# The gate inputs of an LSTM, laid out by gate part instead of by token, in a kernel for eight cores

## The chip, the cores and the metric

The kernel runs on all 8 cores of one Trainium2 chip, as two dies of four cores. The metric is the device time in microseconds (us) of the slowest core. The profile is one execution, read on its slowest core, core 0.

## What is computed

The whole program is four layers of a conditioned network with experts, for 4 sequences of 512 tokens and width 256. Two cores share a sequence. The part that this document is about is the second layer's LSTM, which runs over the 512 tokens of a sequence and is computed in full by each core:

```python
x_proj = jnp.einsum('ntd,df->ntf', x, Wx) + b
def step(carry, xp_t):
    prev_h, prev_c = carry
    h_bar = xp_t + prev_h @ Wh
    i = jax.nn.sigmoid(h_bar[:, 0:Hdim])
    f = jax.nn.sigmoid(h_bar[:, Hdim:2 * Hdim])
    o = jax.nn.sigmoid(h_bar[:, 2 * Hdim:3 * Hdim])
    g = jnp.tanh(h_bar[:, 3 * Hdim:4 * Hdim])
    next_c = f * prev_c + i * g
    next_h = o * jnp.tanh(next_c)
    return ((next_h, next_c), next_h)
_, hs = jax.lax.scan(step, (h0, c0), xs)
```

Before it stands a first layer (a rank-8 adapted product and eight small experts, two kept for each token); behind it the experts of layers two to four, which use the LSTM's output token by token. `x_proj` holds 4 x 256 values for each token. They are the gate inputs.

## The kernel before, in words

**Number format.** A product is made of 16-bit parts: each operand is kept as a high and a low half in fp16, and a product of two is the sum of three products of halves. So the gate inputs too are two fp16 values each.

**The gate inputs.** The tile `XP` has 128 partitions and 512 x 16 fp16 elements on each. The 1024 gate values of a token are 8 gate parts of 128 values; a part lies across the partitions. In the kernel before, the 16 columns of a token (8 parts, each high and low) stand side by side, and the next token follows: element `t * 16 + 2 * pos + v`.

**Who writes them.** The first layer runs over four tiles of 128 tokens (`first(("tile", i), ...)`). A tile ends with stage `xp`, once for each of the eight gate parts: TensorE multiplies (L1339, six products of halves), ScalarE writes the high half with a bias out of PSUM into `XP` (L643), VectorE reads the PSUM bank and that high half and writes the low half (L980), which frees the bank. There are three such banks. Tile 0 does this for its first 32 tokens only, before the LSTM begins; the other 96 tokens are stage `xq`, spread over four slots of tile 1. Tiles 1 to 3 do one `xp` in each of eight slots.

**Who reads them.** In step t of the LSTM, TensorE begins with three seed products (L1398): the identity `IDH` times 6, 6 and 4 columns of `XP` puts the gate inputs of token t into the banks LGA, LGB and LGO. Then it adds the 48 products with the recurrent weights (L1385, L1390), of 1 or 2 columns each. VectorE sums the pairs (L857), ScalarE takes tanh (L606, L608), VectorE makes the cell (L862), ScalarE its tanh (L611), VectorE the new state H (L870, L871, L873), and the next step needs H.

**The order of the work.** It is written out by hand. Each engine runs an LSTM step and then what the plan (`PLAN`) puts into the slot behind it; `slot()` issues the next step. A slot in the tables is thus one LSTM step, and all engines keep the same order of slots. All other work, the experts of layers two to four included, lies in the slots of the 512 steps; only the last window's tail lies behind them. An engine works its queue in order, so a VectorE operation of a slot stands ahead of VectorE's sums of the next step.

The 54 us before the first step load and split weights; from some 240 us on DMA brings in the expert weights, and the two halves are written back to memory; later windows read them again.

Of the kernel before, what the change touches and what calls it, by code (L numbers as in the profile page):

```python
# [18 lines left out]
T = 512  # L19
# [25 lines left out]
GC = GATES // P  # L45
# [214 lines left out]
def adaln_lstm_moe(nc, a, out, split):  # L260
    with ExitStack() as ctx:
        def sb(name, shape, dt=F32):
            return ctx.enter_context(nc.sbuf_tensor(name, shape, dt))
# [31 lines left out]
        IDF, IDH, IDS = sb("IDF", [P, P]), sb("IDH", [P, P], F16), sb("IDS", [P, P], F16)  # L295
# [30 lines left out]
        XP = sb("XP", [P, T * GC * 2], F16)  # L326
# [38 lines left out]
        V, A_, PE, G = nc.vector, nc.scalar, nc.tensor, nc.gpsimd  # L365
# [34 lines left out]
        def d_at(part, stage, i=0):  # L400
            return D_AT[part, stage, i]
# [35 lines left out]
        def tokens(part, stage):  # L437
            return (0, AHEAD) if part == ("tile", 0) else (AHEAD, P) if stage == "xq" else (0, P)

        def xp_view(part, stage, pos, v):  # L440
            lo, hi = tokens(part, stage)
            at = (part[1] - (stage == "xq")) * P
            return XP[:, :].rearrange("p (t q) -> p t q", q=2 * GC)[:, at + lo:at + hi, 2 * pos + v]

        @block.sync
        def _(sp):
# [127 lines left out]
        def _(act):  # L574
# [60 lines left out]
            def first(part, n, slot):  # L635
                def tanh0(_):
                    act.wait_ge(g_diff, diffs(part, 1))
                    A_.activation(SM[0:n, 21:22], SM[0:n, 20:21], ACT.Tanh, scale=0.5).then_inc(g_tanh, 1)

                def xp(pos, stage="xp"):  # L640
                    m, (lo, hi) = GATE_AT[pos], tokens(part, stage)
                    act.wait_ge(d_fill, d_at(part, stage, pos) + 1)
                    A_.activation(xp_view(part, stage, pos, 0), dbank(part, stage, pos)[:, 0:hi - lo], ACT.Identity,  # L643
                                  bias=LB0[:, m:m + 1]).then_inc(d_hi, 1)

                run(part, slot, {
                    "xT": lambda _: hi(part, "xT", QH[:, 0:C * n], C * n),
                    "y0T": lambda _: hi(part, "y0T", ZH[:, 0:C * n], C * n, IS),
                    "tanh0": tanh0,
                    "h0T": lambda i: hi(part, "h0T", KH[:, i * C * n:(i + 1) * C * n], C * n, i=i),  # L650
                    "x1T": lambda _: hi(part, "x1T", XH[:, 0:C * n], C * n),
                    "xp": xp,
                    "xq": lambda pos: xp(pos, "xq"),
                })
# [121 lines left out]
        def _(dve):  # L776
# [160 lines left out]
            def first(part, n, slot):  # L937
# [39 lines left out]
                def xp(pos, stage="xp"):  # L977
                    m, (at, to) = GATE_AT[pos], tokens(part, stage)
                    hi_done(part, stage, pos)
                    V.scalar_tensor_tensor(xp_view(part, stage, pos, 1), dbank(part, stage, pos)[:, 0:to - at], LB0[:, m:m + 1],  # L980
                                           xp_view(part, stage, pos, 0), ALU.add, ALU.subtract).then_inc(d_free, 1)
# [351 lines left out]
        def _(pe):  # L1333
# [37 lines left out]
            def step(t):  # L1371
                n = t + 1
                h = H16[t % 2]
                if t % P == 0 or t == AHEAD:

                    pe.wait_ge(d_free, d_at(*((("tile", 1), "xq") if t == AHEAD else (("tile", t // P), "xp")), GC - 1) + 1)

                def wh(w, c, pos):
                    m = GATE_AT[pos]
                    o = OFF["Wh_ifo"] + c * 768 + m * P if m < 6 else OFF["Wh_g"] + c * 256 + (m - 6) * P  # L1380
                    return w[:, o:o + P]

                def low(bank, at, m, c):
                    for k in range(m):
                        ins = PE.matmul(bank[:, 2 * k:2 * k + 1], wh(WL, c, at + k), h[:, 2 * c:2 * c + 1], start=False, stop=False)  # L1385
                    return ins

                def high(bank, at, m, c):
                    for k in range(m):
                        ins = PE.matmul(bank[:, 2 * k:2 * k + 2], wh(WH, c, at + k), h[:, 2 * c:2 * c + 2],  # L1390
                                        start=False, stop=c == C - 1 and k == m - 1)
                    return ins

                for (bank, at, m), read in zip(GATES3, l_gate):
                    if t:
                        pe.wait_ge(read, t)
                    o = t * 2 * GC + 2 * at
                    PE.matmul(bank[:, 0:2 * m], IDH[:, :], XP[:, o:o + 2 * m], start=True, stop=False)  # L1398

                for c in range(C):  # L1400
                    pe.wait_ge(l_hi[c], n)
                    for gates in GATES3[0:2]:
                        low(*gates, c)
                pe.wait_ge(l_lo, n)
                for gates, ready in zip(GATES3[0:2], l_pre):
                    high(*gates, 0)
                    high(*gates, 1).then_inc(ready, 1)
                for c in range(C):
                    low(*GATES3[2], c)
                high(*GATES3[2], 0)  # L1410
                high(*GATES3[2], 1).then_inc(l_pre[2], 1)
# [340 lines left out]
            pe.wait_ge(dw_lo, 1)  # L1752
            first(("tile", 0), P, none)
            slot = Slots(step, 0)
            for i in range(1, TILES):
                first(("tile", i), P, slot)
# [7 lines left out]
            for m in range(C):  # L1764
                slot()
                for c in range(C):
                    PE.matmul(AP_[0][:, NQ + m:NQ + m + 1], tmp("WhhT", P, c * D + m * P), col("condT", 1, c),
                              start=c == 0, stop=c == C - 1)
# [4 lines left out]
            for q in range(NQ):  # L1773
                for i in range(4):
                    o = i * NOWN + OWN_AT[q]
# [151 lines left out]
```

## Time and profile before

| | us |
|---|---|
| median of 3 runs | 1222.38 |
| lowest, highest | 1218.0, 1227.96 |
| profiled execution, its own time | 1233.19 |
| its span on core 0 (the slowest of 1201.7 to 1231.4) | 1231.4 |

| engine | busy us | share of the span |
|---|---|---|
| TensorE (PE) | 1069.4 | 87% |
| TensorE's weight loads (PEld) | 907.1 | 74% |
| VectorE (DVE) | 884.5 | 72% |
| ScalarE (ACT) | 577.5 | 47% |
| GpSimd (POOL) | 11.1 | 1% |

The times of the engines overlap. No engine is full over the whole span: in some stretches the loop from state to state sets the pace, in others TensorE's queue. TensorE's granted clock is 0.50 of full speed, its lower level of 1.2 GHz, in every stretch from 59 us to 1128 us. The first LSTM step begins at 58.2 us, and the last seed product is at 1128 us.

### The profile page before, as it was taken

What the parts mean: (1) busy time and instruction counts of PE and PEld (TensorE: products, weight loads), DVE (VectorE), ACT (ScalarE), POOL (GpSimd) and SP (SyncE); (2) the same over time, 40 slices, a digit from 0 to 9 for tenths busy, and PEclk for the clock granted to TensorE, in tenths of its full rate; (3) what the DMA queues carried; (4) which work ended last, traced back from release to release, by engine and by line L of the source; (5) the groups of instructions that cost most, each with busy time, mean ns of one, the idle gap of its engine ahead of it and who ended that gap; (6) DMA issues with size and microseconds to landing.
All of it is one profiled execution on the core that took longest, in us unless ns stands there. A gap on an engine that the chain in (4) does not pass through costs nothing.

```text
span 1231.4 us, 56196 instructions; the slowest of 8 cores (1201.7 to 1231.4 us)
## 1 busy us (share of the span) xinstructions
PE 1069.4 (87%) x22268; PEld 907.1 (74%) x22268; DVE 884.5 (72%) x6982; ACT 577.5 (47%) x3189; POOL 11.1 (1%) x26
## 2 busy tenths in 40 slices
PE   6599888998867888888999999998999998998865
PEld 2377777776644555557999999897899897877854
DVE  1677777777767777777777777777877677787345
ACT  2345445444545555554555555333556553334631
POOL 1000000000000000000000000000000000000000
PEclk9655555555555555555555555555555555555788
DMA  9400000001499979977232323101134442110740
GB/s 270 136 3 3 3 3 3 3 3 43 116 255 245 255 230 261 267 230 248 82 111 101 140 107 138 43 31 71 38 108 172 144 162 84 71 71 2 249 167 3
DMA packets 39733, 143.88 MB, mean 117 GB/s; under 512 B 4440, under 2 KB 5096, under 8 KB 31021
## 3 DMA queue, kind: packets, MB, share of 16 engines
q1 hardware_dynamic: 39197, 139.63, 35.9%
q8 instruction: 175, 2.87, 1.0%
q14 instruction: 89, 0.73, 0.2%
q0 software_dynamic: 272, 0.66, 0.2%
HBM read 114.84 MB, written 25.43 MB: 114 GB/s over the span
## 4 chain that ended last, share of the span: by engine, by line
PE 53%; DVE 17%; issue 11%; DMA 10%; ACT 8%; SPq 1%; DVEq 1%; POOL 0%; POOLq 0%
PE DP L1456 12%; DMA EW<-in_factors 8%; PE AP L1456 6%; PE LGA L1385 6%; PE LGA L1390 5%; PE LGB L1390 5%; PE LGB L1385 5%; PE LGO L1390 3%; PE LGO L1385 3%; DVE H L870 3%; ACT TC L611 3%; PE AP L1361 2%; DVE XP L980 2%; ACT TG L606 2%; DVE EW L1325 2%
## 5 line engine op out<-in xcount | busy, mean ns | idle before, releaser
L606 ACT ACTIVATE TG<-LGA 128x3 f32<-128x3 f32 x512 | 88.3, 172 | 491.1 <-DVE LGA L857 490.6
L1385 PE MATMUL LGA<-H,WL 128*128 128x1 f16 x3072 | 198.8, 167 | 38.2 <-DVE H L870 32.0
L1385 PEld LDWEIGHTS LGA<-H,WL 128*128 128x128 f16 x3072 | 161.3, 105 | 54.9 <-DVE H L870 49.4
L870 DVE SCALAR_TENSOR_TENSOR H<-TOG,TC 128x1 f16<-128x1 f32 x1024 | 141.6, 162 | 83.6 <-ACT TC L611 43.2
L1385 PE MATMUL LGB<-H,WL 128*128 128x1 f16 x3072 | 194.1, 165 | 0.4 <-issue 0.4
L611 ACT ACTIVATE TC<-DC 128x1 f32<-128x1 f32 x1024 | 161.9, 199 | 15.6
L857 DVE TENSOR_REDUCE LGA<-LGA 128x3 f32<-128x6 f32 x512 | 94.0, 184 | 97.5 <-PE LGA L1390 89.0
L1390 PE MATMUL LGA<-H,WH 128*128 128x2 f16 x3072 | 159.1, 167 | 2.8 <-issue 2.7
L1385 PEld LDWEIGHTS LGB<-H,WL 128*128 128x128 f16 x3072 | 161.1, 104 | 0.5 <-issue 0.5
L1390 PE MATMUL LGB<-H,WH 128*128 128x2 f16 x3072 | 153.1, 165 | 2.7 <-issue 2.7
L1398 PEld LDWEIGHTS LGA<-XP,IDH 128*128 128x128 f16 x512 | 66.9, 131 | 115.6 <-ACT TG L606 83.3
L862 DVE SCALAR_TENSOR_TENSOR WORK<-TG 128x2 f32<-128x2 f32 x1024 | 135.1, 157 | 20.4 <-ACT TG L606 7.4
L1456 PE MATMUL AP<-QH,EW 128*128 128x115 f16 (+2 forms) x960 | 126.5, 258 | 7.0 <-issue 7.0
L1456 PE MATMUL DP<-GH,EW 128*128 128x115 f16 (+2 forms) x960 | 124.6, 256 | 6.0 <-issue 6.0
L1385 PE MATMUL LGO<-H,WL 128*128 128x1 f16 x2048 | 125.6, 165 | 1.5 <-issue 1.5
L1390 PE MATMUL LGO<-H,WH 128*128 128x2 f16 x2048 | 125.6, 165 | 0.5 <-issue 0.5
L1390 PEld LDWEIGHTS LGA<-H,WH 128*128 128x128 f16 x3072 | 121.7, 105 | 3.5 <-issue 2.9
L1398 PE MATMUL LGA<-XP,IDH 128*128 128x6 f16 x512 | 102.6, 200 | 24.8 <-ACT TG L606 20.3
L1390 PEld LDWEIGHTS LGB<-H,WH 128*128 128x128 f16 x3072 | 121.6, 104 | 3.0 <-issue 3.0
L1361 PE MATMUL AP<-EW,HD 128*8 128x256 f32 (+1 forms) x156 | 81.6, 639 | 30.4 <-DMA EW<-in_factors 28.8
L1456 PE MATMUL DP<-GL,EW 128*128 128x115 f16 (+2 forms) x480 | 103.1, 256 | 1.6 <-issue 1.6
L1456 PE MATMUL AP<-QL,EW 128*128 128x115 f16 (+2 forms) x480 | 104.4, 257 | 0.0
(283 smaller groups left out, 2654.8 us busy)
## 6 DMA issues: line engine op xcount, KB each, us to landing
EW<-split_weights SPq DMA_DIRECT2D x66, 1024.0 KB, 7.7
EW<-in_stream SPq DMA_DIRECT2D x48, 512.0 KB, 7.0
split_weights<-EW SPq DMA_DIRECT2D x48, 512.0 KB, 8.8
EW<-in_factors SPq DMA_DIRECT2D x32, 256.0 KB, 8.0
EW<-in_factors SPq DMA_DIRECT2D x8, 512.0 KB, 13.4
EW<-in_resident SPq DMA_DIRECT2D x8, 512.0 KB, 13.8
EW<-in_tmpw SPq DMA_DIRECT2D x6, 256.0 KB, 9.6
EW<-in_resident SPq DMA_DIRECT2D x2, 256.0 KB, 13.9
```

What stands on the lines that cost most here:

```text
L606: A_.activation(TG[:, 4 * c:4 * c + 3], (LGA, LGB)[c][:, 8:11], ACT.Tanh, scale=1.0 / 128).then_inc(l_gate[c], 1)
L611: A_.activation(TC[:, c:c + 1], DC[:, c:c + 1], ACT.Tanh, scale=0.5).then_inc(l_tanh[c], 1)
L857: V.tensor_reduce(bank[:, 8:8 + m], bank[:, 0:2 * m].rearrange("p (m v) -> p m v", v=2), AX.X, ALU.add).then_inc(summed, 1)
L862: V.scalar_tensor_tensor(WORK[:, 2 * c:2 * c + 2], TG[:, 4 * c:4 * c + 2], 1.0, TG[:, 4 * c + 2:4 * c + 4], ALU.add, ALU.mult, accum_out=D ...
L870: V.scalar_tensor_tensor(h16[:, c, 0:1], TOG[:, c:c + 1], 1.0, TC[:, c:c + 1], ALU.add, ALU.mult).then_inc(l_hi[c], 1)
L980: V.scalar_tensor_tensor(xp_view(part, stage, pos, 1), dbank(part, stage, pos)[:, 0:to - at], LB0[:, m:m + 1], xp_view(part, stage, pos, 0 ...
L1325: ins = V.scalar_tensor_tensor(lo_, src, gain, hi, ALU.mult, ALU.subtract)
L1361: return PE.matmul(AP_[1][0:R, at:at + w], HD[:, o:o + R], src[:, at:at + w], start=row_ == 0, stop=row_ == C * R - 1 and at + w == 512)
L1385: ins = PE.matmul(bank[:, 2 * k:2 * k + 1], wh(WL, c, at + k), h[:, 2 * c:2 * c + 1], start=False, stop=False)
L1390: ins = PE.matmul(bank[:, 2 * k:2 * k + 2], wh(WH, c, at + k), h[:, 2 * c:2 * c + 2], start=False, stop=c == C - 1 and k == m - 1)
L1398: PE.matmul(bank[:, 0:2 * m], IDH[:, :], XP[:, o:o + 2 * m], start=True, stop=False)
L1456: return PE.matmul(dst, l_, r_, start=start and j == 0, stop=stop and j == 3 * len(terms) - 1)
```

## The change

`XP` keeps its size. The element of token t, part pos and half v moves from `t * 16 + 2 * pos + v` to `(2 * pos + v) * 512 + t`. ScalarE and VectorE now write the tokens of one part into elements side by side (2 bytes apart; before, 32 bytes), and VectorE reads the high half in the same way. The seed product's moving operand, which was 6 or 4 elements side by side, now has a step of 512 elements (1,024 bytes). Instructions, their order, their shapes and their waits are the same on every engine.

```diff
@@ xp_view
             lo, hi = tokens(part, stage)
             at = (part[1] - (stage == "xq")) * P
-            return XP[:, :].rearrange("p (t q) -> p t q", q=2 * GC)[:, at + lo:at + hi, 2 * pos + v]
+            return XP[:, :].rearrange("p (q t) -> p q t", t=T)[:, 2 * pos + v, at + lo:at + hi]
@@ step, TensorE
                     if t:
                         pe.wait_ge(read, t)
-                    o = t * 2 * GC + 2 * at
-                    PE.matmul(bank[:, 0:2 * m], IDH[:, :], XP[:, o:o + 2 * m], start=True, stop=False)
+                    inputs = XP[:, :].rearrange("p (q t) -> p q t", t=T)[:, 2 * at:2 * (at + m), t]
+                    PE.matmul(bank[:, 0:2 * m], IDH[:, :], inputs, start=True, stop=False)
```

## Rows read from the trace of the kernel before

**Rows 1.** Windows: stretch, length, busy (count) by engine, clock, DMA share, GB/s.
```profile
500.00:870.00 370.00, 346.70 (x7558) 318.84 (x7555) 284.44 (x2366) 183.07 (x1070) 1.99 (x3) 0.50 0.37 124
```

**Rows 2.** Chain of waits, 99 to 103.7 us: start, length, engine, tile, line.
```profile
by line: DVE XP L980 32.4%; ACT XP L643 30.0%; ACT TC L611 18.8%; ACT TG L606 7.7%; DVE WORK L862 7.7%; issue 4.0%; DVE LGA L857 3.4%
98.88 0.29 ACT TC L611 x2
99.17 0.71 ACT XP L643
...
99.90 0.76 DVE XP L980
...
101.17 0.29 ACT TC L611 x2
```

**Rows 3.** Groups by line and form, the writes of XP: busy, mean ns.
```profile
L643 ACT ACTIVATE XP<-DP,LB 128x128 f16<-128x128 f32 x24 | 19.0, 790 | 0.2
L643 ACT ACTIVATE XP<-DP,LB 128x96 f16<-128x96 f32 x8 | 4.3, 736 | 0.1
L643 ACT ACTIVATE XP<-DP,LB 128x32 f16<-128x32 f32 x8 | 2.7, 395 | 1.5 <-PE DP L1339 1.3
L980 DVE SCALAR_TENSOR_TENSOR XP<-DP,LB,XP 128x128 f16<-128x128 f32 x24 | 18.3, 764 | 5.0 <-ACT XP L643 5.0
L980 DVE SCALAR_TENSOR_TENSOR XP<-DP,LB,XP 128x96 f16<-128x96 f32 x8 | 4.1, 676 | 0.4 <-ACT XP L643 0.2
L980 DVE SCALAR_TENSOR_TENSOR XP<-DP,LB,XP 128x32 f16<-128x32 f32 x8 | 2.8, 352 | 1.5 <-ACT XP L643 0.8
```

**Rows 4.** Groups by line and form, like operations on elements side by side.
```profile
L678 ACT ACTIVATE TT<-AP,B 128x115 f32<-128x115 f32 x80 | 23.8, 348 | 3.5 <-PE AP L1456 3.0
L678 ACT ACTIVATE TT<-AP,B 128x63 f32<-128x63 f32 x80 | 20.4, 305 | 18.4 <-PE AP L1456 18.0
L882 DVE SCALAR_TENSOR_TENSOR QL<-DP,QH 128x126 f16<-128x126 f32 x4 | 1.1, 287 | 2.8 <-ACT QH L616 2.8
L891 DVE TENSOR_TENSOR ZL<-TT,ZH 128x63 f16<-128x63 f32 x4 | 0.9, 226 | 2.8 <-ACT ZH L626 2.8
```

**Rows 5.** Timeline, step at 98.9 us: start, length, engine, line, count.
```profile
99.55 0.16 DVE L874 TENSOR_SCALAR TG<-DC 128x2 f32<-128x2 f32 x1
99.69 0.32 PE L1390 MATMUL LGA<-H,WH 128*128 128x2 f16 x6
```

**Rows 6.** Timeline, two ordinary steps behind each other: ScalarE's tanh of the cell.
```profile
62.22 0.29 ACT L611 ACTIVATE TC<-DC 128x1 f32<-128x1 f32 x2
...
64.03 0.33 ACT L611 ACTIVATE TC<-DC 128x1 f32<-128x1 f32 x2
```

**Rows 7.** Timeline, VectorE's XP writes of tile 0 and tile 1.
```profile
54.70 3.48 DVE L980 SCALAR_TENSOR_TENSOR XP<-DP,LB,XP 128x32 f16<-128x32 f32 x8 [0.84 <-ACT XP L643]
...
61.08 0.62 DVE L980 SCALAR_TENSOR_TENSOR XP<-DP,LB,XP 128x96 f16<-128x96 f32 x1 [0.25 <-ACT XP L643]
...
75.69 1.43 DVE L980 SCALAR_TENSOR_TENSOR XP<-DP,LB,XP 128x96 f16<-128x96 f32 x3
```

**Rows 8.** Timeline, TensorE around the seed products of a step at 601 us.
```profile
601.47 0.30 PE L1456 MATMUL AP<-QL,EW 128*128 128x115 f16 x1
...
601.56 0.21 PE L1398 MATMUL LGA<-XP,IDH 128*128 128x6 f16 x1
...
601.63 0.17 PE L1398 MATMUL LGB<-XP,IDH 128*128 128x6 f16 x1
...
601.66 0.17 PE L1398 MATMUL LGO<-XP,IDH 128*128 128x4 f16 x1
...
601.69 0.22 PE L1385 MATMUL LGA<-H,WL 128*128 128x1 f16 x3
```

**Rows 9.** Waits of the whole span: total us, times, longest.
```profile
PEld LGA L1385 <- DVE H L870: 49.4, 157, 0.5
PEld AP L1361 <- DMA EW<-in_factors: 29.9, 13, 5.1
```

## The prediction, made before the change was timed

> **What bounds the kernel now.** I read the busy time by stretch first, then the chain of waits, then the groups of the instructions that touch XP, and last the timeline of single steps. In the experts' stretch TensorE is busy for 346.7 of 370 us [rows 1]: there its queue sets the pace, and whatever is added to a step on TensorE is added to the time. The stretches in which tiles 1 to 3 make their gate inputs are different. The chain at 99 us goes through both writes of XP: ScalarE's tanh of the cell, ScalarE's XP, VectorE's XP, VectorE's sum, and round again. The two XP writes have 62% of it [rows 2]. The reader is to see in these rows that TensorE is not in the chain at all: VectorE's sums of the next step stand in its queue behind the low half, which waits for the high half. One round is 101.17 - 98.88 = 2.29 us.
>
> **The writes.** The same number of instructions in the same places become shorter or not by the layout alone. ScalarE takes 790 ns for 128 columns and VectorE 764 ns [rows 3]. Like operations on elements side by side take 348 ns for 115 columns with a bias (ScalarE, 305 for 63, so 0.83 ns a column) and 287 ns for 126 (VectorE, the same operation out of PSUM with an fp16 source and an fp16 output; a plain subtraction takes 226 for 63, so some 0.97 a column) [rows 4]. By those slopes I take for 128, 96 and 32 columns: ScalarE 359, 332 and 279 ns, VectorE 289, 258 and 196. The step of 32 bytes thus costs ScalarE, which only writes, 431 / 128 = 3.4 ns a column and VectorE, which also reads with it, 3.7. What remains is what of this lies on the chain.
>
> **24 steps with 128 columns (tiles 1 to 3).** The saving can't be the sum of both, 0.43 + 0.47 = 0.90 us a step, since another path takes over. ScalarE's XP ends at 99.88 [rows 2], so it began at 99.09, and would end at 99.45; VectorE's would then wait for its own L874, which ends at 99.71, and end at about 100.0. The products that the sum waits for end at 99.69 + 0.32 = 100.01 [rows 5]. So the recurrence itself sets the pace, and a step should take what an ordinary one takes: 64.03 - 62.22 = 1.81 us [rows 6]. 2.29 - 1.81 = 0.48 us a step, 24 times: **11.5 us**. The cover is thin: with VectorE's write 60 ns longer than I take it the saving falls by about that, 1.4 us in all. Bounds: 0.40 and 0.60 a step, 9.6 to 14.4.
>
> **Tile 1's eight parts with 96 columns.** They stand as 1, 2, 3 and 2 in four steps; the one and the three have rows [rows 7]. The low halves stand there behind other VectorE work, so ScalarE's part is mostly hidden. A low half falls by 676 - 258 = 0.42 us. Two steps with two: 0.84 each. The step with three: 1.43 now, and 3 x 0.26 = 0.78 then, 0.7. The step with one: between the low half's 0.42 and both halves' 0.82, I take 0.6. Together **3.0 us**; bounds 2 and 3.4.
>
> **Tile 0's eight parts with 32 columns, before the first step.** 3.48 us for eight, 0.44 each against 0.35 of busy time [rows 3, 7]: the loop of product, high half, low half and freed bank over three banks sets it. It loses 0.12 (395 to 279) and 0.16 (352 to 196) of some 1.3 us, so 0.09 a part, and the last part loses 0.28 whole: **1.0 us**; bounds 0.7 and 1.6. The writes save 15.5 us, bounds 12 and 19.
>
> All later work hangs in slots of the steps, so the shift is carried to the end. 13 waits for factor rows [rows 9] lie behind it, but their loads are freed by slots too and move with them: nothing is given back there unless the memory itself is the bound.
>
> **The read.** The three seed products of each of the 512 steps get a moving operand with a step of 1,024 bytes. No operand of TensorE has such a step in this trace. The seeds follow each other every 0.03 us, and a 115-column product takes 0.09 to 0.10, 0.85 ns a column [rows 8]. So six columns need 5 ns, and the rest of the 0.03 is the next product's weight load: some 22 ns are free. Lower bound: nothing, because of this cover. Upper bound: the write's 3.7 ns on each of 16 columns and no cover, 59 ns a step. Not all steps feel it. TensorE waited for H behind the seeds in 157 steps [rows 9], and the steps of tiles 1 to 3 above belong to them; 512 - 157 = 355 steps would pay, 21 us. The nearest row is ScalarE's write, 3.4 ns a column: 6 x 3.4 = 20 ns, which just fits into the 22 free. I take a little over nothing, 5 ns a step, **2 us**. A gain is excluded: three products with one column of H are 0.22 long and one is 0.17, so they follow each other every 0.03 as well [rows 8], and the time between seeds is not the read's.
>
> The rows show that 32 bytes between elements cost two engines 3.4 and 3.7 ns a column. The Trainium skill (SBUF — State Buffer, on "cachelines") has a rule behind this: SBUF has lines of 16 bytes, an engine keeps its rate while it stays within a line, eight 16-bit elements, and pays for each access that goes to another. The writes agree with it; and it speaks against the other half of the change, since the seed's 12 bytes now lie on six lines. The Vector Engine (DVE) Microarchitecture Reference (Measured stream behaviour on trn2) has 1.73 ns a column for a source that hops 4 KiB at every element, against 1.054: by that an estimate of 0.68 x 16 = 11 ns a step uncovered, and 4 us in place of my 2.
>
> **The sum.** 11.5 + 3.0 + 1.0 - 2 = 13.5 us. The profiled execution took 1233.2 us (its span 1231.4 and 1.8 around it) and would take 1219.7. It was 10.8 us above the median of the runs, 1222.4; from the median the same 13.5 us give **1208.9 us**, 1.1% less.
>
> **Rivals.**
> - **The seeds are exposed.** The cover fails by half or whole, because a strided read holds up the next weight load; 10 to 21 us are paid (30 to 59 ns in 355 steps). For it: the free time and the price are within 2 ns of each other, and a price of 5 ns a column would break the cover. Against it: the weight load behind a 115-column product lies wholly beside that product's read, 0.09 from the one to the next. 1222.4 - 15.5 + 10 to 21 is 1217 to 1228.
> - **Slower.** The strided read costs 4.5 ns a column more (ScalarE's slope between 32 and 96 columns is 341 / 64 = 5.3, less 0.83) and the weight load can't run beside it at all: 72 + 14 = 86 ns in 355 steps, 30 us. From 28 us, that is 79 ns a step, the whole is over 1% slower. 1222.4 - 15.5 + 30 = 1237. It needs two unlikely things together.
> - **The writes stay long.** If not the step but the bank or the bias made them long, the change would do nothing: 1222. Against it stand the rows on like operations with bias and with the same source [rows 4].
> - **Given back at the DMA.** If loads set the time between 240 and 500 us, part of the saving returns as waits for factor rows; 5 to 8 us come back: 1214 to 1217.
> - **More falls away.** The loop's other parts close up and 0.6 us a step goes, with no cost for the read: 1203.
>
> **Numbers.** Forecast 0.60, seeds exposed 0.15, slower 0.05, writes stay long 0.03, given back 0.10, more falls away 0.07. 1% is 12.2 us, about what a measurement of this kernel can tell from no change. The forecast's own range is 12 to 19 less 0 to 5, and the runs scatter by 4: 0.43 of its 0.60 lie beyond 1%, and with "more" that makes 0.50 for faster. Slower is the one rival and a little of "exposed": 0.06. The rest, 0.44, is within 1%. The range goes from 1202 ("more", with scatter) to 1224 ("exposed" by some three quarters).
>
> **What would show it.** ScalarE's XP at about 360 ns and VectorE's at about 290 for 128 columns; XP gone from the chain at 99 us and rounds of 1.81 us; the first step at about 57.2 us and the end of tile 3's gate inputs some 15 us earlier. From there to the last seed the stretch should be as long as before within 2 us; if it is 15 to 30 us longer while the seeds stand more than 0.03 us apart, the seeds are exposed. A round of 2.0 us or more in tiles 1 to 3, or writes above 400 ns, would make the prediction wrong at its first terms.

## The result and the profile after

The changed kernel takes 1205.82 us (median of 15 runs, 1200.24 to 1217.88), the kernel before, run beside it 15 times, 1222.38 us. The ratio is 0.986, with a 95% interval of 0.983 to 0.989: 16.6 us less by the medians, 13 to 21 by the interval. 1208.9 was forecast, with a range of 1202 to 1224.

The groups of XP's writers, on core 0 (busy, mean ns, idle before), answer to [rows 3]:

```profile
L643 ACT ACTIVATE XP<-DP,LB 128x128 f16<-128x128 f32 x24 | 8.8, 367 | 1.4
L643 ACT ACTIVATE XP<-DP,LB 128x96 f16<-128x96 f32 x8 | 2.3, 330 | 0.2
L643 ACT ACTIVATE XP<-DP,LB 128x32 f16<-128x32 f32 x8 | 2.1, 286 | 1.5 <-PE DP L1339 1.3
...
L980 DVE SCALAR_TENSOR_TENSOR XP<-DP,LB,XP 128x128 f16<-128x128 f32 x24 | 8.4, 351 | 0.0
L980 DVE SCALAR_TENSOR_TENSOR XP<-DP,LB,XP 128x96 f16<-128x96 f32 x8 | 2.2, 310 | 0.1
L980 DVE SCALAR_TENSOR_TENSOR XP<-DP,LB,XP 128x32 f16<-128x32 f32 x8 | 2.0, 251 | 1.4 <-ACT XP L643 0.8
```

Less than half of the length is left at 128 columns: 790 to 367 ns, 764 to 351. The chain of waits on core 0 where tile 2 makes its gate inputs (start, length, engine, tile, line) answers to [rows 2]:

```profile
by line: PE DP L1339 35.0%; PE LGA L1385 19.2%; PE LGA L1390 14.1%; PE LGB L1385 9.6%; PE LGB L1390 9.6%; PE LGO L1390 4.3%; PE LGO L1385 4.3%; issue 2.4%; PE LGB L1398 1.9%; PE LGO L1398 1.3%; PE LGA L1398 0.5%
...
98.43 0.24 PE LGA L1385 x3
...
98.92 0.23 PE LGA L1390 x6
99.15 0.16 PE LGB L1390 x6
99.31 0.11 PE LGO L1385 x4
99.42 0.11 PE LGO L1390 x4
99.52 0.66 PE DP L1339 x6
100.19 0.01 PE LGA L1398
100.19 0.03 PE LGB L1398
100.22 0.02 PE LGO L1398
100.25 0.04 issue
100.29 0.24 PE LGA L1385 x3
```

The reader is to see that neither write of XP is left in it, and that a round is 100.29 - 98.43 = 1.86 us. TensorE's whole queue now passes for the chain. But the recurrence is just as long, as the timeline of the same step shows:

```profile
97.98 0.33 ACT L611 ACTIVATE TC<-DC 128x1 f32<-128x1 f32 x2
98.22 0.29 DVE L870 SCALAR_TENSOR_TENSOR H<-TOG,TC 128x1 f16<-128x1 f32 x2
98.43 0.24 PE L1385 MATMUL LGA<-H,WL 128*128 128x1 f16 x3
98.77 0.35 DVE L980 SCALAR_TENSOR_TENSOR XP<-DP,LB,XP 128x128 f16<-128x128 f32 x1
99.19 0.17 DVE L857 TENSOR_REDUCE LGA<-LGA 128x3 f32<-128x6 f32 x1
...
99.83 0.33 ACT L611 ACTIVATE TC<-DC 128x1 f32<-128x1 f32 x2
```

ScalarE's tanh of the cell starts at 97.98 and again 1.85 us later, and TensorE's first product with H starts at 98.43, just behind the first of the two writes of H that begin at 98.22. TensorE had waited 0.04 us for it, the "issue" of the chain. The low half of XP ends at 98.77 + 0.35 = 99.12, 0.07 before the sum. So three paths close within 0.1 us of each other.

The rest is read best from the length of each LSTM step: from the start of one step's tanh of the cell to the next one's, the median of the eight cores in the profiled execution, added up. Up to step 120 their total differs by 0.5 us at most between the cores of a kernel, so that small differences count there.

| stretch (steps) | what lies in it | before | after |
|---|---|---|---|
| 0 to 16 | tile 1; its steps 0, 6, 7, 8 hold the 96-column writes | 34.49 | 32.24 |
| 16 to 75 | the 24 steps with 128-column writes | 123.47 | 112.21 |
| 75 to 120 | no writes of XP; seeds in each step | 89.35 | 89.36 |
| 120 to 230 | expert weights come in; 235 to 253 by core before, 235 to 249 after | 240.5 | 238.8 |
| 230 to 386 | experts of the first window | 310.2 | 310.7 |
| 386 to 511 | experts of the second window | 252.9 | 254.1 |

Of the 24 steps one takes 1.85 us where it took 2.30, and the first of each tile 1.85 where it took 2.50. Up to the first seed, the time from VectorE's first low half went from 58.23 - 54.70 = 3.53 us to 56.93 - 54.21 = 2.72. So 2.25 + 11.26 + 0.81 = 14.3 us come from the places named, and nothing measurable from any other: from step 120 on the cores of one kernel lie up to 18 us apart, so the last three rows could hide 1 or 2 us either way. (The seeds, which all of these steps hold, are followed one by one below.) The remaining 2 us to the medians' 16.6 lie within the interval.

### The profile page after: what moved, and what is told of

It is laid out like the page before. It is cut to its first block, busy times and chain, and to the rows that moved or that the text cites. A ratio compares the mean times of both kernels' runs of the same rounds, so it can differ in the third digit from the quotient of the medians.

```text
span 1210.1 us, 56196 instructions; the slowest of 8 cores (1190.8 to 1210.1 us)
## 1 busy us (share of the span) xinstructions
PE 1063.3 (88%) x22268; PEld 907.5 (75%) x22268; DVE 879.8 (73%) x6982; ACT 569.8 (47%) x3189; POOL 11.1 (1%) x26
## 4 chain that ended last, share of the span: by engine, by line
PE 57%; DVE 15%; issue 11%; DMA 10%; ACT 6%; SPq 1%; DVEq 1%; POOL 0%; POOLq 0%
PE DP L1456 13%; DMA EW<-in_factors 8%; PE LGA L1385 7%; PE AP L1456 6%; PE LGA L1390 6%; PE LGB L1390 5%; PE LGB L1385 5%; PE LGO L1390 3%; PE LGO L1385 3%; DVE H L870 3%; ACT TC L611 2%; DVE EW L1325 2%; PE DP L1339 2%; PE AP L1361 2%; DMA EW<-in_resident 1%
## 5 line engine op out<-in xcount | busy, mean ns | idle before, releaser
L857 DVE TENSOR_REDUCE LGA<-LGA 128x3 f32<-128x6 f32 x512 | 86.7, 169 | 94.8 <-PE LGA L1390 84.8
L1398 PEld LDWEIGHTS LGA<-XP,IDH 128*128 128x128 f16 x512 | 68.1, 133 | 107.2 <-ACT TG L606 74.6
L1398 PE MATMUL LGA<-XP,IDH 128*128 128x6 f16 x512 | 104.4, 204 | 22.8 <-ACT TG L606 19.6
```

Of the source, the lines that this page charges most:

```text
L857: V.tensor_reduce(bank[:, 8:8 + m], bank[:, 0:2 * m].rearrange("p (m v) -> p m v", v=2), AX.X, ALU.add).then_inc(summed, 1)
L1398: PE.matmul(bank[:, 0:2 * m], IDH[:, :], inputs, start=True, stop=False)
```

## The experiments

**Theory A**: the gain is the two writes' length on the loop and nothing else; TensorE reads with a step more slowly, but the next weight load covers it for six columns. **Rivals**: the strided read costs on TensorE and hides part of a larger gain; any step in a write costs the same; relieved memory traffic makes the gain. Each kernel's steps are compared with the table above, since a whole time scatters by up to 18 us from run to run; kernels for which no ratio is given were timed once.

**The seeds without the step.** It leaves the token's own values out.

```diff
@@ step, TensorE, against the changed kernel
-                    inputs = XP[:, :].rearrange("p (q t) -> p q t", t=T)[:, 2 * at:2 * (at + m), t]
+                    inputs = XP[:, 0:2 * m]
```

> The changed kernel, but the seed products read elements 0 to 5 (or 0 to 3) of XP, side by side, in place of the token's own elements: the same work with no step in the read, and other numbers. Theory A (the weight load beside it covers the strided read): every step keeps its length, the stretch from step 75 to step 120 stays at 89.35 us, the 24 steps with gate inputs at 1.85, and the time against the kernel before is 0.986, as for the change. Rival (the read costs something on TensorE): the seed products' 171 and 167 ns fall to the 166 of before and the stretch of 45 steps, whose products fill TensorE, gets 0.2 to 2 us shorter; over 512 steps 3 to 20 us, a ratio of 0.97 to 0.98.

1205.56 us, ratio 0.987 (0.980 to 0.994). Steps 16 to 75: 112.19; steps 75 to 120: 89.32 against 89.36. The seeds of the changed kernel, and then those of this one (duration ns minimum/median/maximum):

```profile
L1398 PE MATMUL LGB<-XP,IDH x512: 171/172/192, 57.0 to 1090.5; 128*128 128x6 f16 x171
...
L1398 PE MATMUL LGO<-XP,IDH x512: 167/168/190, 57.0 to 1090.5; 128*128 128x4 f16 x171
```

```profile
L1398 PE MATMUL LGB<-XP,IDH x512: 166/168/188, 57.0 to 1096.4; 128*128 128x6 f16 x171
...
L1398 PE MATMUL LGO<-XP,IDH x512: 166/166/188, 57.0 to 1096.4; 128*128 128x4 f16 x171
```

The step adds 4 to 5 ns to a seed of six columns and next to nothing to the steps: 0.04 us over 45 of them, under 1 ns a step. Nor do the products behind the seeds start later. Over all 512 steps on core 0 the median distances from the three seeds to the product behind each are 71, 28 and 28 ns in the kernel before, 71, 28 and 27 in the changed one, and 71, 28 and 27 here. The rival that the seeds cost 3 to 20 us falls; the ratio alone, with its wide interval, could not have told.

**What a step costs TensorE.** One more product of 128 columns ahead of the seeds, in three layouts: on the kernel before, on the changed one, and again on the kernel before. The seed writes over it.

```diff
@@ on the kernel before: side by side
+                    if at == 0:
+                        PE.matmul(bank[:, 0:128], IDH[:, :], XP[:, 0:128], start=True, stop=True)
@@ on the changed kernel: 1,024 bytes
+                    if at == 0:
+                        PE.matmul(bank[:, 0:128], IDH[:, :], XP[:, :].rearrange("p (q t) -> p t q", t=T)[:, 0:8, :], start=True, stop=True)
@@ on the kernel before: 32 bytes
+                    if at == 0:
+                        PE.matmul(bank[:, 0:128], IDH[:, :], XP[:, :].rearrange("p (t q) -> p q t", q=2 * GC)[:, 0:4, 0:32], start=True, stop=True)
```

> The kernel before with one more product in each step ahead of the seeds: the identity times 128 columns of XP that lie side by side (the 8 tokens 0 to 7), into LGA, where the seed then writes over it. It is the measure for the two others: some 107 ns from its start to the next product's, 0.83 ns a column. All theories expect this; a step gets 0.11 us longer where TensorE sets the pace.

> The changed kernel with the same extra product of the same 128 values, now each 1,024 bytes behind the last. Theory A (TensorE reads a step more slowly, too little for six columns to show beyond the weight load; the seed's product grew from 166 to 171 ns at six columns): about 1 ns a column more, 210 to 240 ns to the next product. Rival 1 (TensorE pays what the writes paid, 3.4 to 3.7 ns a column, and only the 22 ns of cover hid it): 540 to 580 ns. Rival 2 (a step costs TensorE nothing but a start of 5 ns): 107 to 115 ns.

> The kernel before with the same extra product of 128 columns, each 32 bytes behind the last (32 tokens of 4 columns). Theory A: as with 1,024 bytes, 210 to 240 ns, the price does not grow with the step. Rival (small steps are the dear ones, as in the writes): 400 to 560 ns.

The timelines on core 0 near 1001 us: side by side, then 1,024 bytes, then 32 bytes (L1398 is the extra product, L1400 are the seeds behind it).

```profile
1001.77 0.30 PE L1398 MATMUL LGA<-XP,IDH 128*128 128x128 f16 x1
1001.87 0.21 PE L1400 MATMUL LGA<-XP,IDH 128*128 128x6 f16 x1
...
1001.94 0.17 PE L1400 MATMUL LGB<-XP,IDH 128*128 128x6 f16 x1
```

```profile
1000.02 0.39 PE L1398 MATMUL LGA<-XP,IDH 128*128 128x128 f16 x1
1000.24 0.19 PE L1400 MATMUL LGA<-XP,IDH 128*128 128x6 f16 x1
...
1000.28 0.17 PE L1400 MATMUL LGB<-XP,IDH 128*128 128x6 f16 x1
```

```profile
1001.24 0.41 PE L1398 MATMUL LGA<-XP,IDH 128*128 128x128 f16 x1
1001.47 0.19 PE L1400 MATMUL LGA<-XP,IDH 128*128 128x6 f16 x1
...
1001.51 0.17 PE L1400 MATMUL LGB<-XP,IDH 128*128 128x6 f16 x1
```

0.10, 0.22 and 0.23 us to the next product, at the granted clock of 0.50, the lower level of 1.2 GHz: 0.8, 1.7 and 1.8 ns a column. Part of the difference comes back at once: to the product after the next it is 0.17, 0.26 and 0.27 us, so 0.09 to 0.10 us more for 128 columns with a step. A step thus costs TensorE 0.7 to 1.0 ns a column, about one more column time, and it matters little whether it is 32 or 1,024 bytes. The whole kernels agree in the order: steps 75 to 120 took 90.96, 92.90 and 93.18 us, and steps 230 to 386 319.9, 330.4 and 332.1. Over those 156 steps the extra product adds 62, 126 and 140 ns a step, less than its own length, which would fit if not every step waits for TensorE. So a read with a step is not free. Six columns of it are here, since 6 x 1.7 = 10 ns lie within the 27 to 28 from one seed's start to the next's, where the next weights are loaded. Theory A's 210 to 240 ns held for both strided probes; that side by side a step grows by 0.11 us did not.

**Which step a write pays for.** Bank by bank: a token's six (four) elements side by side, the next token 12 (8) bytes on; the seed has no step.

```diff
-            return XP[:, :].rearrange("p (q t) -> p q t", t=T)[:, 2 * pos + v, at + lo:at + hi]
+            first_, m = next((a_, m_) for _, a_, m_ in GATES3 if a_ <= pos < a_ + m_)
+            block_ = XP[:, 2 * first_ * T:2 * (first_ + m) * T].rearrange("p (t q) -> p t q", q=2 * m)
+            return block_[:, at + lo:at + hi, 2 * (pos - first_) + v]
@@ TensorE
-                    inputs = XP[:, :].rearrange("p (q t) -> p q t", t=T)[:, 2 * at:2 * (at + m), t]
+                    o = 2 * at * T + 2 * m * t
+                    inputs = XP[:, o:o + 2 * m]
```

> XP laid out bank by bank: for LGA and LGB the 6 elements of a token side by side and the next token 12 bytes on, for LGO 4 elements and 8 bytes. The seed reads side by side as in the kernel before, the writes step by 12 or 8 bytes in place of 32 or 2. Theory A (a write pays for the step of 32 bytes, not for any step): the writes of 128 columns take near the changed kernel's 367 and 351 ns and the steps with gate inputs 1.85 us. Rival (any step out of side by side costs): 500 to 790 ns and rounds of 1.9 to 2.3 us, 1 to 11 us of the gain lost.

1211.4 us, ratio 0.993 (0.989 to 0.997), between the two kernels. The means of the groups on core 0 (640 and 612 ns, which the expectation for the pairs below takes for the price of 12 bytes) mix the two steps; the lengths of a tile's six-element parts (first) and of its last two parts, with four elements and 8 bytes, stand apart in two windows (ns minimum/median/maximum):

```profile
L982 DVE SCALAR_TENSOR_TENSOR XP<-DP,LB,XP x6: 644/647/650, 94.4 to 104.7; 128x128 f16<-128x128 f32 x6
L645 ACT ACTIVATE XP<-DP,LB x5: 668/672/672, 95.8 to 104.0; 128x128 f16<-128x128 f32 x5
```

```profile
L645 ACT ACTIVATE XP<-DP,LB x2: 526/536/546, 106.1 to 108.1; 128x128 f16<-128x128 f32 x2
L982 DVE SCALAR_TENSOR_TENSOR XP<-DP,LB,XP x2: 504/505/506, 106.6 to 108.7; 128x128 f16<-128x128 f32 x2
```

At 12 bytes ScalarE takes 672 ns and at 8 bytes 526 to 546, against 790 at 32 and 367 at 2. The steps with writes take 2.06 us (2.27 the first of a tile, 1.82 and 1.99 in the last two of a tile, where the four-element parts lie), and steps 16 to 75 116.8 us: 4.6 of the 11.3 us are lost. Theory A's guess that only the step of 32 bytes is dear is refuted; the rival's numbers held.

**Pairs.** The high and the low half of a token side by side: the writes step by 4 bytes, the seed reads pairs 2,048 bytes apart.

```diff
-            return XP[:, :].rearrange("p (q t) -> p q t", t=T)[:, 2 * pos + v, at + lo:at + hi]
+            return XP[:, :].rearrange("p (q t v) -> p q t v", t=T, v=2)[:, pos, at + lo:at + hi, v]
@@ TensorE
+                    inputs = XP[:, :].rearrange("p (q t v) -> p q t v", t=T, v=2)[:, at:at + m, t, :]
```

> XP with the high and the low half of a token side by side, part by part: the writes step by 4 bytes, the seeds read pairs that lie 2,048 bytes apart. Theory A (12 bytes cost 640 and 612 ns for 128 columns, 32 bytes 790 and 764, 2 bytes 367 and 351: the price grows with how few elements a line of memory gives): near 400 to 450 ns, and the 24 steps with gate inputs near 1.85 us. Rival (any step out of side by side has the same price): 600 ns or more and steps of 2.0 to 2.1 us.

The groups on core 0:

```profile
L980 DVE SCALAR_TENSOR_TENSOR XP<-DP,LB,XP 128x128 f16<-128x128 f32 x24 | 8.8, 366 | 0.0
```

```profile
L643 ACT ACTIVATE XP<-DP,LB 128x128 f16<-128x128 f32 x24 | 9.8, 408 | 1.4
```

Theory A held but for VectorE, which did better than its 400 to 450: 408 and 366 ns, near the 367 and 351 of side by side, and the steps as in the changed kernel (112.22 us for steps 16 to 75, 32.26 for 0 to 16; 1208.0 us in one run). So the price of a write's step, for ScalarE at 128 columns, is 41 ns at 4 bytes, 159 to 179 at 8, 305 at 12 and 423 at 32. The seeds' medians are back at 168 and 166 ns: with six columns in pairs 2,048 bytes apart no price is seen. Whether a long product read in pairs is free was not run. The Trainium skill (SBUF — State Buffer, on "cachelines") has lines of 16 bytes, full rate with at least two accesses in a line, and so eight 16-bit elements of free step. By it a step of 8 bytes, two accesses in a line, should be free, yet it costs 159 ns or more. The measurement decides. The lines themselves fit better than the rule on them: 128 elements 4, 8, 12 and 32 bytes apart lie on 32, 64, 96 and 128 lines of 16 bytes, and from 32 lines on each further one costs ScalarE some 4 ns (41 ns at 32 lines, 305 at 96, 423 at 128). That is an estimate from four points; no run varied anything that would prove it.

**The length alone.** The changed kernel with each write made twice: both, ScalarE's alone, VectorE's alone. The edit on each engine has this form:

```diff
+                    A_.activation(xp_view(part, stage, pos, 0), dbank(part, stage, pos)[:, 0:hi - lo], ACT.Identity,
+                                  bias=LB0[:, m:m + 1])
+                    A_.drain()
                     A_.activation(xp_view(part, stage, pos, 0), dbank(part, stage, pos)[:, 0:hi - lo], ACT.Identity,
                                   bias=LB0[:, m:m + 1]).then_inc(d_hi, 1)
```

> The changed kernel with every write of XP made twice, on ScalarE and on VectorE, a drain between them: the layout and the strided seed of the change, with writes as long as before or longer. Theory A (only the length of the two writes on the loop counts): the loop runs through both again, with 2 x 367 and 2 x 351 ns and two drains, and the 24 steps take 2.2 to 2.5 us; the time goes back to that of the kernel before, a ratio of 0.99 to 1.01. Rival (the gain comes from memory traffic that the layout relieves, for other engines too): the time stays near the changed kernel's, ratio 0.985 to 0.99.

> Only ScalarE's write made twice, with a drain between. Theory A: high half until 0.8 us behind the tanh of the cell, then VectorE's 0.35 us: the loop takes some 2.29 - 0.76 + 0.35 = 1.88 us in the 24 steps, near the changed kernel's 1.85, so one long write of the two is hidden and the two together are not. Rival (each write counts by itself): half of the loss of both doubled, 2.05 to 2.1 us.

> The changed kernel with only VectorE's write of XP made twice, a drain between. Theory A (the low half stands in VectorE's queue between its operation on the cell's copy and the next step's sums, and has some 0.07 us to spare there): 0.35 us and a drain more put it 0.3 to 0.4 us behind the products, a little of which the sums win back, so the 24 steps take 2.05 to 2.15 us and the stretch from step 16 to step 75 some 5 to 7 us more than 112.2. Together with the run of ScalarE's write made twice (114.84) that leaves a part of the 11.6 us of both for the two together. Rival (the two add): 112.2 + 11.6 - 2.6 = 121.2.

| written twice | usual step of the 24, us | steps 16 to 75, us | against the changed kernel, us |
|---|---|---|---|
| none (the change) | 1.85 | 112.2 | |
| ScalarE | 1.89 and 2.02 in turn | 114.8 | +2.6 |
| VectorE | 2.04 | 116.5 | +4.3 |
| both | 2.33 | 123.8 | +11.6 |

Both together took 1224.3 us (ratio 1.004, 1.000 to 1.008): the whole gain is gone with the layout unchanged. The chain of that kernel at 99 us on core 0:

```profile
98.64 0.38 ACT XP L646
99.02 0.03 issue
99.04 0.35 DVE XP L983
99.39 0.03 DVEq L985
99.42 0.06 issue
99.48 0.35 DVE XP L986
99.83 0.09 DVE LGA L860
```

It is the chain of [rows 2] again. The gain is thus the length of the writes, not relief elsewhere; steps 75 to 120, with no writes in them, did not gain at all. 2.6 and 4.3 don't add to 11.6, since, by this reading, either long write first uses up what cover the loop leaves. VectorE's expectation (5 to 7) was somewhat high, and ScalarE's (1.88) missed the turn: the chain passes through both of its writes in one step and through the second alone in the next. What sets that turn stays open.

**The bias out of the low half.** The low halves hold other numbers.

```diff
-                    V.scalar_tensor_tensor(xp_view(part, stage, pos, 1), dbank(part, stage, pos)[:, 0:to - at], LB0[:, m:m + 1],
+                    V.scalar_tensor_tensor(xp_view(part, stage, pos, 1), dbank(part, stage, pos)[:, 0:to - at], 0.0,
```

> The changed kernel with the bias left out of VectorE's low half: a constant 0.0 stands where the column of biases stood, so the low halves hold other numbers. Theory A (the 62 ns by which the write of 128 columns missed the estimate of 289 are the price of the column operand, and they are hidden): the write takes 285 to 295 ns, and every step keeps its length, 112.2 us from step 16 to step 75. Rival (the 62 ns are on the loop and make the step 1.85 in place of 1.81): steps of 1.81 to 1.82 and 111.2 us.

The group on core 0:

```profile
L980 DVE SCALAR_TENSOR_TENSOR XP<-DP,XP 128x128 f16<-128x128 f32 x24 | 7.0, 291 | 0.0
```

291 ns, where the prediction had 289 for a write with the bias. So a column of biases in place of a constant costs VectorE 60 ns here. Steps 16 to 75 are at 112.20: in the 24 steps the 60 ns are hidden, and 1.85 us is the recurrence's and TensorE's own. In tile 1, where writes stand behind each other, steps 6, 7 and 8 fall from 2.48, 2.32 and 2.40 to 2.36, 2.13 and 2.28.

## Why the prediction came out as it did

The sign and the mechanism held: the loop through two long writes gave way to the recurrence. The size held too, in part by luck. The writes were put at 15.5 us and gave 14.3; the 2 us taken off for the read did not occur, and without them the forecast would have been 1206.9. Most terms of the writes were a little too high, one of them by a wrong reading, and what the first step of each tile gives beyond the others had been left out.

- **24 steps, 11.5 us**: measured 11.3 for the stretch. The step came to 1.85, not 1.81. The 1.81 of [rows 6] belongs to a step that follows a stalled one: it starts with VectorE's sums already drawn together. Free steps in a row (25 and 26, 36 and 37) take 1.85 in both kernels, and the steps behind each group (24, 48, 72) rose from 1.82 to 1.85 with the change. That the drawn-together sums are the reason is read from the timelines; no run tests it. The first step of each tile, 2.50 before, had not been counted and gave 0.2 us more, three times.
- **VectorE's write, 289 ns**: 351. The like operation in [rows 4] has a constant where this one has a column of biases. It ends at 99.12 and the sum starts at 99.19: the thin cover that was named held by 0.07 us, and the missed 60 ns cost nothing there.
- **Tile 1, 3.0 us**: 2.25, the term with the wrong reading. Two saved lengths of 0.42 were added for each pair of writes. But writes behind each other overlap on VectorE: the three of [rows 7] take 1.43 us though one lasts 0.62 to 0.76, for they end 0.40 us apart. In the changed kernel they end 0.23 apart:

```profile
73.30 0.77 DVE L980 SCALAR_TENSOR_TENSOR XP<-DP,LB,XP 128x96 f16<-128x96 f32 x3
```

  A pair thus saves 0.31 for the first and 0.17 for the second, 0.48 and not 0.84 (step 6: 2.96 to 2.48). The three save 0.67 (2.99 to 2.32) against the 0.7 predicted, since there the lengths had been taken from the row as a whole, and the single one 0.64 against 0.6.
- **Tile 0, 1.0 us**: 0.81. The loop over three banks went from 3.48 / 8 = 0.44 to 2.66 / 8 = 0.33 a part, a little more than the 0.09 taken. The last part's further 0.28 was too much: VectorE's write of 32 columns fell by 101 ns (352 to 251) and not by 156, again for the column of biases.

```profile
54.21 2.66 DVE L980 SCALAR_TENSOR_TENSOR XP<-DP,LB,XP 128x32 f16<-128x32 f32 x8 [0.76 <-ACT XP L643]
```

- **The read, 2 us**: nothing that shows, by the products' starts in all 512 steps and by steps 75 to 120. The cover was right, and wider than taken: the first seed has 0.07 us to the second already in [rows 8], not 0.03. The price behind it, taken from ScalarE's write as 3.4 ns a column, is 0.7 to 1.0 ns on TensorE.
- **The sum, 13.5 us**: 14.3 by the steps, 16.6 by the medians. The rivals "exposed" and "slower" fall by the seeds' starts and by the whole time, "writes stay long" by the lengths. "Given back" wanted 5 to 8 us less: the interval of 13 to 21 us leaves no room for that beside the 14.3, though steps 120 to 230 scatter too much to show it by themselves. "More falls away" did not occur in the steps, where the 24 gave 0.45 and not 0.60.

## What to carry to other kernels

Lay data out for the side that moves many elements in a latency-bound loop, and let the step fall on a reader with few columns under a weight load; here 16 strided columns a step were free, and 128 of them cost about 0.1 us more than side by side. A mean length is not a pitch: for operations behind each other, read the row of their group in the timeline. Take the length of a free step from several in a row, not from the one behind a stall. And take the price of an operation from one with the same operands: a column of biases in place of a constant was 60 ns.

## What the runs showed of the hardware

A 16-bit write with a step makes an operation of ScalarE or VectorE much longer: at 32 bytes by 3.3 and 3.2 ns a column (423 and 413 ns over 128 columns; VectorE also reads a source with that step). The price grows with the step: 41 ns at 4 bytes, some 170 at 8, 305 at 12 and 423 at 32, for ScalarE over 128 columns. These are the lengths of operations, which is what a loop pays that waits for one of them. Where VectorE's writes stand behind each other, their ends move apart by 0.40 - 0.23 = 0.17 us for 96 columns, 1.8 ns a column.

TensorE's read pays less: 0.7 to 1.0 ns a column from start to start, about one more column time, nearly alike at 32 and at 1,024 bytes. With six columns the product itself is 4 to 5 ns longer, and what follows it starts no later.
